# Third phase: VectorE's work in another order, places scattered beside rows; fourth phase: results scattered block by block, rows loaded by SyncE, three of its shared groups moved into the third phase's last rounds

### Which function is being tuned?

```python
x = x + tanh(g_xattn[2]) * _L2_xattn_ref(_layernorm(x), ctx_1024, ...)   # "x" work below
x = x + tanh(g_ffn[2]) * _L2_ffn_ref(_layernorm(x), ...)                 # "f"
x = x + tanh(g_xattn[3]) * _L3_xattn_ref(ctx_1024, ctx_1024, _layernorm(x), mask, ...)   # "n"
x = x + tanh(g_ffn[3]) * _L3_ffn_ref(_layernorm(x), ...)                 # "e" and the fourth phase

def _L3_ffn_ref(x, router_w, router_bias, gate_w, up_w, down_w, sgate_w, sup_w, sdown_w):
    TOPK = 4                                    # of 32 experts, each 256 -> 128 -> 256
    flat = x.reshape(B * T, D)                  # 4096 tokens, D = 256
    scores = softmax(flat @ router_w.T + router_bias)
    topk_scores, topk_idx = top_k(scores, TOPK)
    topk_scores = topk_scores / clip(topk_scores.sum(-1), 1e-12)
    h = silu(einsum('nd,ehd->neh', flat, gate_w)) * einsum('nd,ehd->neh', flat, up_w)
    expert_out = einsum('neh,edh->ned', h, down_w)
    out = (take(expert_out, topk_idx) * topk_scores).sum(axis=1)
    return out + silu(flat @ sgate_w.T) * (flat @ sup_w.T) @ sdown_w.T      # the shared expert, 256 -> 512 -> 256
```

### Which lines change?

Phase A fills a DRAM table of places, one number per cell, with spare rows. Phase C writes for each routed row, beside the row itself, where its result is to go (token and choice), by an indirect DMA of 4 bytes per row. In phase D SyncE reads each block's row number into a register and loads the rows by a direct DMA and the weights by the same number; Pool scatters each block's result rows to their places; at the end SyncE loads results in token order, four choices together. ScalarE loads the shared groups' tokens. Groups 0 to 2 of the shared expert (`late`) are computed in phase C, rounds 13 to 19, group 3 ahead of the blocks, and groups 4 to 7 behind them. VectorE's list in a round of phase C is put in another order.

```diff
--- before.py
+++ after.py
@@ -89,6 +89,8 @@
+LATE = 3
+CHOICES = 4
@@ -175,10 +177,12 @@
+                    self.places = s_("places", [P, K, T], U32)
...
-                self.results = nc.dram_tensor(f"{tag}_results", (self.NB * P, D), F32, kind="Internal").ap()
+                result_rows = self.NB * P if K == 1 else K * T * P + (EXPERTS + 1) * T * P
+                self.results = nc.dram_tensor(f"{tag}_results", (result_rows, D), F32, kind="Internal").ap()
...
@@ -434,6 +443,11 @@
+                        sp.wait_ge(empty_made, 2)
+                        sp.dma_start(cell_place[0:in_cells, :].rearrange("(p n) o -> p (n o)", p=P), empty[:, 0:1024]).then_inc(empty_stored, 16)
+                        sp.dma_start(cell_place[in_cells:in_cells + T * P, :].rearrange("(p n) o -> p (n o)", p=P), empty[:, 1024:1056])\
+                          .then_inc(empty_stored, 16)
...
@@ -1451,7 +1470,7 @@
-            WB, XB, YB = (4 if K == 1 else 8), 4, 8
+            WB, XB, YB = (4 if K == 1 else 8), (4 if K == 1 else 8), 4
...
@@ -1502,13 +1523,14 @@
-                    yk = s_("yk", [P, YB, D])
+                    yk = s_("yk", [P, YB, K, D])
...
-                acc_order = [("total",), ("inverse",)] + [("dn", t) for t in range(4 * first, 4 * early)] + [("y", u) for u in range(NB)]
+                acc_order = [("total",), ("inverse",)] + [("dn", t) for t in range(4 * first, 4 * early)] + [("y", u) for u in range(6)] + [("places",)] * finish
+                acc_order += [("y", u) for u in range(6, NB)]
@@ -1529,35 +1551,60 @@
+                        placed_last = sem(ctx, f"{tag}_last_places_scattered")
+                        numbered = sem(ctx, f"{tag}_blocks_numbered")
+                        places_gathered = sem(ctx, f"{tag}_places_gathered")
+                        places_cast = sem(ctx, f"{tag}_places_cast")
...
-                        placed = sem(ctx, f"{tag}_slots_placed")
...
-                            sp.dma_start(wd[:], w_experts[:, :, WS:WN].rearrange("e p n -> p e n")).then_inc(downs_loaded, 16)
-                        sp.wait_ge(experts_ready, 1)
-                        for u in range(NB):
-                            e = sp.value_load(block_expert[u % P:u % P + 1, u // P:u // P + 1], min_val=0, max_val=E - 1)
-                            if u >= WB:
-                                if finish:
+                            sp.dma_start(wd[:], w_experts[0:E, :, WS:WN].rearrange("e p n -> p e n")).then_inc(downs_loaded, 16)
+                        if finish:
+                            ac.wait_taken(sp, ("inverse",))
+                            sp.wait_ge(scattered, 16 * 2 * K)
+                            for u in range(NB):
+                                if u % 4 == 0:
+                                    _, numbers = nc.values_load_multi_w_load_instructions(block_row[0:1, u:u + 4], engines=(mybir.EngineType.SP,),
+                                                                                          min_val=0, max_val=(EXPERTS + 1) * T - 1)
+                                n = numbers[u % 4]
+                                if u >= XB:
+                                    rg.wait_full(sp, ("x", u - XB))
+                                sp.dma_start(xg[:, u % XB, :], cells.rearrange("(n p) d -> n p d", p=P)[bass.ds(n, 1), :, :].rearrange("o p d -> (o p) d"))\
+                                  .then_inc(loaded[u % XB], 16)
+                                if u >= WB:
...
-                                else:
+                                sp.dma_start(we[:, u % WB, :], w_experts[bass.ds(n // T, 1), :, 0:WS].rearrange("o p n -> (o p) n")).then_inc(weighted[u % WB], 16)
+                            for i in range(XB):
+                                sp.wait_ge(stored[i], 16 * ((NB - 1 - i) // XB + 1))
+                            def results_in(t):
+                                sp.dma_start(yk[:, t % YB, :, :].rearrange("p k d -> p (k d)"),
+                                             r.results[K * P * t:K * P * t + K * P, :].rearrange("(p k) d -> p (k d)", k=K)).then_inc(gathered[t % YB], 16)
+                            for t in range(YB):
+                                results_in(t)
+                            for b in range(B):
+                                sp.wait_ge(added, 2 * K * (b + 1))
+                                for t in range(2 * b + YB, min(2 * b + YB + 2, T)):
+                                    results_in(t)
+                                sp.dma_start(out.rearrange("b (t p) d -> b p t d", p=P)[b], x_all[:, 2 * b:2 * b + 2, :]).then_inc(out_stored, 16)
+                            sp.wait_ge(out_stored, 16 * B)
+                        else:
+                            sp.wait_ge(experts_ready, 1)
+                            for u in range(NB):
+                                e = sp.value_load(block_expert[u % P:u % P + 1, u // P:u // P + 1], min_val=0, max_val=E - 1)
+                                if u >= WB:
...
-                            sp.dma_start(we[:, u % WB, :], w_experts[bass.ds(e, 1), :, 0:WS].rearrange("o p n -> (o p) n")).then_inc(weighted[u % WB], 16)
-                        for u in range(first + 2, G):
-                            rg.wait_full(sp, ("sgu", u - 2, 3))
-                            sp.dma_start(xt[u % 2], r.turned[:, :, 512 * u:512 * u + 512]).then_inc(xt_loaded[u % 2], 16)
-                        if not finish:
+                                sp.dma_start(we[:, u % WB, :], w_experts[bass.ds(e, 1), :, 0:WS].rearrange("o p n -> (o p) n")).then_inc(weighted[u % WB], 16)
+                            for u in range(first + 2, G):
+                                rg.wait_full(sp, ("sgu", u - 2, 3))
+                                sp.dma_start(xt[u % 2], r.turned[:, :, 512 * u:512 * u + 512]).then_inc(xt_loaded[u % 2], 16)
...
-                        if finish:
-                            for b in range(B):
-                                sp.wait_ge(added, 2 * K * (b + 1))
-                                sp.dma_start(out.rearrange("b (t p) d -> b p t d", p=P)[b], x_all[:, 2 * b:2 * b + 2, :]).then_inc(out_stored, 16)
-                            sp.wait_ge(out_stored, 16 * B)
@@ -1569,26 +1616,29 @@
-                            pool.iota(lane[:], [[0, 1]], base=0, channel_multiplier=1, allow_small_or_imprecise_dtypes=True).then_inc(consts, 1)
...
-                            pool.wait_ge(scattered, 16 * 2 * K)
-                        ac.wait_taken(pool, ("inverse",))
-                        for u in range(NB):
-                            if u >= XB:
-                                rg.wait_full(pool, ("x", u - XB))
-                            pool.indirect_dma_start(out=xg[:, u % XB, :], out_offset=None, in_=cells if finish else r.rows,
-                                                    in_offset=bass.IndirectOffsetOnAxis(ap=token_idx[:, u:u + 1], axis=0)).then_inc(loaded[u % XB], 16)
-                        if finish:
-                            pool.wait_ge(placed, 1)
-                            for i in range(XB):
-                                pool.wait_ge(stored[i], 16 * ((NB - 1 - i) // XB + 1))
-                        for n, (t, k) in enumerate(wanted):
-                            if n >= YB:
-                                pool.wait_ge(added, n - YB + 1)
-                            pool.indirect_dma_start(out=yk[:, n % YB, :], out_offset=None, in_=r.results,
-                                                    in_offset=bass.IndirectOffsetOnAxis(ap=slots[:, k, t:t + 1], axis=0)).then_inc(gathered[n % YB], 16)
+                            for k in range(K):
+                                for t in range(2):
+                                    scatter_place(pool, B - 1, t, k, placed_last)
+                            pool.wait_ge(numbered, 1)
+                            pool.wait_ge(placed_last, 16 * 2 * K)
+                            for c in range(2):
+                                pool.indirect_dma_start(out=place_rows[:, c, :], out_offset=None, in_=cell_place.rearrange("(n p) o -> n (p o)", p=P),
+                                                        in_offset=bass.IndirectOffsetOnAxis(ap=block_u32[:, c:c + 1], axis=0)).then_inc(places_gathered, 16)
+                            ac.wait_taken(pool, ("places",))
+                            for u in range(NB):
+                                ac.wait_taken(pool, ("y", u))
+                                pool.indirect_dma_start(out=r.results, out_offset=bass.IndirectOffsetOnAxis(ap=place[:, u:u + 1], axis=0),
+                                                        in_=yb[:, u % XB, :], in_offset=None).then_inc(stored[u % XB], 16)
+                        if not finish:
+                            ac.wait_taken(pool, ("inverse",))
+                            for u in range(NB):
+                                if u >= XB:
+                                    rg.wait_full(pool, ("x", u - XB))
```

(200 more changed lines are left out.)

33 lines of the change are left out of this document (23 added, 10 removed).

### What did one profiled run look like?

One profiled execution on the slowest core, in us unless ns is written; L12 is line 12 of the kernel. 1 busy time (PEld: TensorE's weight loads), 2 busy tenths in 40 slices (PEclk: granted clock), 3 DMA queues, 4 the chain that ended last, 5 costly groups with the idle time before them and its releaser, 6 DMA issues. The chain is left out here.

```text
span 4285.6 us, 77108 instructions
## 1 busy us (share of the span) xinstructions
PE 3935.5 (92%) x28724; PEld 2770.9 (65%) x28724; DVE 2258.1 (53%) x6853; ACT 1743.4 (41%) x3685; POOL 1065.3 (25%) x1239
## 2 busy tenths in 40 slices
PE   7999999999999999999998899989988888769987
PEld 4666666666666666666665589976655655349854
DVE  4555665566556655665554422136666665344444
ACT  4445554554455445545542211113444443214310
POOL 2221222122212221222120011111122221245556
PEclk9999999999999999999999999998999999879999
DMA  3003303330333033303311169960112211149944
GB/s 115 5 10 116 115 8 111 116 111 12 111 116 108 15 111 116 105 17 111 114 41 45 74 223 334 330 215 23 59 61 67 73 55 45 42 165 327 325 128 138
DMA packets 285451, 472.82 MB, mean 110 GB/s; under 512 B 23008, under 2 KB 224608, under 8 KB 276512
## 3 DMA queue, kind: packets, MB, share of 16 engines
q1 hardware_dynamic: 227632, 371.88, 25.5%
q0 software_dynamic: 24480, 66.88, 5.1%
q10 hardware_dynamic: 32976, 29.13, 2.0%
HBM read 266.74 MB, written 201.06 MB: 109 GB/s over the span
## 5 line engine op out<-in xcount | busy, mean ns | idle before, releaser
L488 POOL TENSOR_SCALAR a_wide_p<-a_wide_p,a_w_inv 128x512 f32<-128x512 f32 x512 | 355.2, 706 | 1430.0 <-DVE a_w_inv L1149 1430.0
L923 ACT ACTIVATE a_wide_p<-a_wide_p,a_row_min 128x512 f32<-128x512 f32 x512 | 363.6, 713 | 143.6 <-DVE a_row_min L1144 143.5
L1219 DVE TENSOR_REDUCE a_q_pad<-ring 128x4 f32<-128x1024 f32 x256 | 300.9, 1218 | 76.3 <-PE ring L712 76.3
L1144 DVE CUSTOM_DVE_ANT_0 a_wide_p<-ring,a_neg_keys 128x512 f32<-128x512 f32 x387 | 256.3, 688 | 135.8 <-PE ring L572 135.7
L572 PE MATMUL ring<-a_qk 64*128 64x512 f32 x774 | 287.9, 640 | 10.7 <-DVE a_wide_pt L1154 4.1
L980 ACT ACTIVATE a_probs<-ring 128x1024 f32<-128x1024 f32 x256 | 250.6, 1019 | 72.8 <-PE ring L726 72.8
L2766 DVE CUSTOM_DVE_ANT_0 shared_w<-ring,c_neg_mask 128x256 f32<-128x256 f32 x512 | 186.5, 421 | 125.9 <-PE ring L2335 62.1
L1666 PE MATMUL ring<-b_xgt,b_we 128*128 128x128 f32 x2016 | 235.7, 275 | 1.0 <-issue 0.5
L1666 PEld LDWEIGHTS ring<-b_xgt,b_we 128*128 128x128 f32 x2016 | 230.1, 192 | 1.5 <-issue 0.7
L2575 ACT ACTIVATE c_probs<-ring 128x1024 f32<-128x1024 f32 x128 | 130.9, 1023 | 246.1 <-PE ring L2327 201.2
L551 PE MATMUL acc<-a_kv_t,shared_w 128*128 128x512 f32 x392 | 191.5, 611 | 1.2 <-ACT a_kv_t L914 1.2
(11 more groups left out here) (452 smaller groups left out, 8503.0 us busy)
## 6 DMA issues: line engine op xcount, KB each, us to landing
d_cells<-a_neg_keys SPq DMA_DIRECT2D x66, 2048.0 KB, 16.5
b_we<-in_experts SPq DMA_DIRECT2D x63, 1536.0 KB
d_we<-in_experts SPq DMA_DIRECT2D x159, 256.0 KB
d_results<-d_yb ACTq DMA_DIRECT2D x159, 128.0 KB
a_k_t<-in_ctx_keys SPq DMA_DIRECT2D x16, 512.0 KB
a_v_pad<-in_ctx_values SPq DMA_DIRECT2D x16, 512.0 KB
c_k_t<-in_ctx_keys SPq DMA_DIRECT2D x16, 512.0 KB, 3.5
c_v_pad<-in_ctx_values SPq DMA_DIRECT2D x16, 512.0 KB, 3.6
```

The lines of the kernel that those rows point to most:

```text
L488: ins = pool.tensor_scalar(wide_p[:, h % 4, t, :], wide_p[:, h % 4, t, :], w_inv[:, t, h:h + 1], 1.0, ALU.mult, ALU.mult)
L923: ins = act.activation(wide_p[:, h % 4, t, :], wide_p[:, h % 4, t, :], ACT.Exp, scale=-1.0, bias=row_min[:, h, t:t + 1], accum_out=row_sum ...
L1144: dve.tensor_tensor_reduce(wide_p[:, h % 4, t, :], wbank(name), neg_keys[w % 2][:], -0.125, 3.0e38, ALU.add, ALU.min, row_min[:, h, t:t + ...
L1219: dve.tensor_reduce(q_pad[:, :, 2 * i:2 * i + 2, HD].rearrange("p t h -> p h t"), s, AX.X, ALU.max, negate=True).then_inc(nr.taken(name), 1)
```

### How fast was the old version?

| | before |
|---|---|
| three runs, median | 4298.54 us (4285.13 to 4300.47) |
| profiled execution | 4287.25 us, span 4285.6 us |
| TensorE busy, granted clock | 3935.5 us (92%), 0.972 |
| VectorE, ScalarE, Pool busy | 2258.1, 1743.4, 1065.3 us |
| phase C, of the span | about 2845 to 3787 us |
| phase D, of the span | 3797 to 4286 us; its blocks about 3825 to 4090 |

### What happened to the run time?

Change in run time: +0.17%.

The changed kernel takes 4305.1 us (median; 4292.6 to 4318.1), the kernel before 4298.5; the ratio is 1.0017, with a 95% interval of 1.0011 to 1.0024. So nothing was gained: the change is slower by 0.17%. The profiled execution after is 4316.16 us (span 4314.4), 29 us over that of before; the two profiled ones lie near opposite ends of their kernels' spreads, so of these 29 us only some 7 are the change's (4305.1 less 4298.5). "Maxima" are VectorE's row maxima of the n attention's scores, eight calls a batch.

A forecast was written before the change was run, and what follows sets the result against it. The block loop was taken as bound twice, by TensorE (49.5 of 50 us) and DMA (1.00). Terms -60 - 5 + 3 + 32 + 3 - 27 = -54 from 4298.5 gave 4244 us, range 4200 to 4282.

The forecast's parts named there:

- the extra scatters of places mostly fit Pool's idle time: +3: Third phase, Pool: eight extra place scatters a round mostly fit into its idle time, adding 3 us.
- The three shared groups moved into phase C, +32: Third phase's last seven rounds: 70 us of TensorE work moves in, only about half the scattered idle time used, +32 us.
- VectorE's order, -27: Third phase's full rounds: moving biases, shares and query norm behind the maxima brings the softened row some 4 us earlier, -27 us.
- The block loop, +3: Expert blocks, bound by TensorE and DMA at 1.67 us each: same bytes, only queues change, Pool's scatter fits, +3 us.
- the risk that I had named: Block loop: row-by-row scatters and one SyncE queue hold blocks at 2.0 us, not 1.67, adding 53 us; no separate chance.
- The part behind the blocks, -60: After the last expert block: four shared groups left, twelve add steps after them; drain from about 193 to 133 us, -60.
- The start of phase D, -5: Start of the expert-block phase: slot arithmetic, behind which TensorE waited 6.7 us, goes away, -5 us.

### Why was the prediction wrong?

The forecast was 4244 us, a gain of 54; measured was a loss of 7. The main cause of the outcome is the 128 small scatters that write each routed row's place, issued by Pool right behind the row scatters: with them alone taken out the kernel takes 4153.8 us, 3.5% less than the kernel before, against 4305.1 us with them. By the ratios on one chip they cost 158 us and eat everything that the rest of the change gives, 150 us. The forecast had the rest at 57 us and the scatters at 3, so it was off in both directions.

- **The step that failed** is "the extra scatters of places mostly fit Pool's idle time: +3". The occupied time is the small part: with Pool filling a tile for at least as long in their stead, the kernel takes 4175.1 us, so it is worth 19 us. But I priced a DMA issue only by the time of its engine. What it does to others is the price, some 138 us: in the trace after, 68 of 80 TensorE signals (semaphores raised at the end of its work) behind a place scatter came over 1 us late (these by 4.6 us on average), and none of 2659 where Pool had begun no indirect DMA for 3 us. ScalarE and VectorE waited for them. With each place scatter held until the one before it had landed, 26 of 233 were late and the kernel took 4240.3 us. In the kernel before, the same was to be seen already: 79 of 162 signals behind its row scatters were late, and ScalarE waited 38.8 us between 3120 and 3500 us where no instruction had just ended (a releaser called "remote"). I had given these waits no term in the stretch where I added scatters. That spacing and removal bring the time back is shown; why TensorE's signals are held is not.
- **The three shared groups moved into phase C, +32.** The stage that took them in, batch 13 to the end of phase C, grew by 67 us, to 277, but mostly not by their doing: without the place scatters, and with the groups still in, it took 201 us against 210 before. What they cost alone no run shows. The term does not follow from its own figures either: half of 61 us of idle time, taken off 70 us of work, leaves 40, not 32.
- **VectorE's order, -27.** The sign was right, the size too small, and the gain was covered. With VectorE's old order put back alone, and with it the place of TensorE's counting matmuls, the kernel is 106 us slower than the changed one; without place scatters nine full rounds of phase C take 406 us against 465 before. The row that I went by, 33.6 us of TensorE waiting for the softened row, told of one wait, and not of what the round would be without it; the 4 us a round that I took from it stood in no row. How much comes from the order itself is open. In the last round before any scatter it gave 2.4 us (43.4 against 45.8), in the full rounds 6.5 us with the place scatters gone (58 us in nine). So most of its worth lies in the rounds with routing and scatters. Fewer late signals go with it (34 of 184 behind row scatters, where it had been 79 of 162), but Pool's list was rearranged as well, which parts its DMAs into shorter series and had no term in the forecast.
- **The block loop, +3.** It took 23 us more. The loop's time was read as two full resources with the same bytes. After the change neither was full (TensorE 47.22 of 50 us, DMA 0.92), and 57 of 272 signals behind Pool's result scatters were late. With the results stored by ScalarE in block order instead, it took 245 us. Of the risk that I had named, row-by-row scatters and one SyncE queue together at 2.0 us a block, the queue was no risk, since it is the same in that kernel; the scatters were one, but a block took 1.76 us.
- **The part behind the blocks, -60.** It gave 75 us. The mechanism was right (four groups instead of seven, and twelve steps of additions behind them), but it gave nothing for the 128 result gathers that went away with it: TensorE was busy 42.10 of 50 us beside them and is busy 50.00 without. 27 of 47 signals behind those gathers had been late, the late ones by 6.3 us on average. That the gathers held TensorE up is read from the trace alone; no run keeps them in the changed kernel, and the loads of the groups' tokens moved from SyncE to ScalarE with them.
- **The start of phase D, -5.** It gave 7, which fits.

The stages' sum by the traces is +29 us, because the two profiled executions lie near opposite ends of their spreads; the ratio of the timed ones, 1.0017, is what counts.

### What carries over to other kernels?

Price an indirect DMA on Pool not by its 0.96 us of issue, but by what TensorE's consumers wait while it and its neighbours go out; look for waits of ScalarE and VectorE on a "remote" releaser beside series of them. Keep such DMAs apart (here a wait for the landing of the one before, 78 us of 4300), and keep series of them short. Storing the results from ScalarE instead of scattering them gave 28 us, but in block order: a kernel that does so must still bring them into token order, and that price is not in the 28 us. When several parts are changed at once, a sum of nearly zero can be a gain of 150 us and a loss of the same size: take the parts out one by one before giving the change up.

### What did the runs show of the hardware?

TensorE's signals were raised 0.015 us after its modelled end (median), except while Pool issued indirect DMAs close behind one another. In phase C of the changed kernel 9% and 4% of the signals behind the first and second DMA of a series (each begun within 2 us of the one before) were over 1 us late, 44% behind the third and 95% behind the fourth, at a distance of 1.27 us; the worst, at the end of phase C, came 23.5 us late. The place in the series does not decide it alone: without place scatters, where the series of scatters mostly end with the fourth, 19 of 23 signals behind the third were late and 4 of 71 behind the fourth. Most late ones are raised once the last DMA of the series has begun (56 of 74 in the full rounds of the changed kernel). ScalarE's and Pool's own signals were never late by over 1 us (459 and 464 matched in the kernel before). It does not depend on the bytes (4 bytes or 1 KB a row: 68 of 80 and 66 of 76), and it was seen behind gathers in a row as well as behind scatters (27 of 47 behind the blocks of the kernel before). Why single row gathers in the block loop of before did next to nothing (4 of 262, some 1.7 us apart) while result scatters at nearly the same pace made 57 of 272 late is open.

The granted clock follows: in phase C of the changed kernel it was 0.89 and 0.91 of full speed in the two stretches from 3120 to 3520 us, without place scatters 1.00 and 0.98. So part of the loss is TensorE at its lower level of 1.2 GHz, in stretches of 3 to 10 us that followed idle time of TensorE: the trace has 15 of them from 3120 to 3520 us, and 2 without place scatters. The kernel before had 7 there, at 0.95 and 0.97.

The Trainium skill (SBUF — State Buffer, "Who interferes with whom") says that DMA never contends with a compute engine and that TensorE and ScalarE never wait on anyone. It speaks of SBUF's ports, and nothing here contradicts it there; but TensorE's signals did come late beside Pool's DMAs, 68 of 80 behind a place scatter, these by 4.6 us on average, and the measurement decides how such a kernel is to be planned.
